# Mixing of experts: half of the scaling from DVE to ACT, the adding of tiles from DVE to PE, and new order tables

## The chip, the cores and the metric

One Trainium2 chip, 8 cores. Each core works on 4 of the 32 sequences by itself; no core talks to another. The metric is the device time of the slowest core, in microseconds. The kernel before takes 592.6 us (median of 3 runs, 591.2 to 593.6).

## The reference

Eight blocks in a row, each added to a residual `x` of 32 sequences x 256 tokens x 128 channels, all in float32: attention with capped scores (a), a LoRA mixture (f), a second attention (b), f again, a delta-rule recurrence (d, s, r), a block called ffn (g1), a gated linear recurrence (h), and ffn again (g2). The change concerns the end of ffn, which runs twice (L1_ffn):

```
h2 = _rmsnorm(x, gamma2)
gate = jax.nn.softmax(h2 @ Wg + bg, axis=-1)
combined = jnp.einsum('btd,edf,bte->btf', h2, We, gate)
return x + combined
```

There are E = 8 experts, each with a 128 x 128 matrix; every token takes all eight, weighted by its gates.

## The kernel before, in words

The 4 sequences of a core are 4 "lanes". A lane's 256 tokens are two tiles (TT = 2) of 128 tokens. `program` (L1443 on) strings a lane's layers together as a generator for each engine; at each `yield` the engine may go over to another lane. Which lane comes next is set by hand-written strings of digits, `ORDER`, one for each engine: the n-th digit says whose next piece is emitted. So each engine has one fixed queue, worked through in order, and the 4 lanes meet only through semaphores. Lanes have their own buffers (`bands_0` to `bands_3`, `arena_0`, ...; the trace leaves the numbers out) and 2 of the 8 PSUM banks each.

`g_layer` is ffn. Its end, called mixing here, runs 8 times (4 lanes x g1, g2). It has four rounds r = 0 to 3; a round is one tile and four of the eight experts (r = 0, 1 are tile 0, r = 2, 3 are tile 1):

- PE multiplies the 128 tokens of the tile with four expert matrices, one 128 x 512 result, into the lane's second PSUM bank (L1191). The bank holds one round, so PE first waits for the scaling of the round before (`wait_gated`).
- DVE scales the four 128 x 128 blocks by the tokens' gates and writes them to SBUF, into `gated` (L1323), for every r, because `GATED_ON_DVE` is (0, 1, 2, 3). The code for the same on ACT is there (four activations with a scale for each token), and not used.
- After the second round of a tile DVE adds the two rounds' blocks (L1329, "joined").
- PE then multiplies the four summed blocks with the identity matrix (L1206), which turns them to channels x tokens (in g1; in g2 it is left in token order) and adds them up in PSUM. In g2 the residual is added in the same way ahead of them (L1201).

A float32 matmul is recorded as two passes, so one call counts twice in the trace's x. Ahead of the mixing, g_layer computes attention over heads token by token: products on DVE (L1114, L1124), sums of them on PE (L1161, L1171), a halving on DVE (L1294), and norms on ACT. `h_layer` lies between g1 and g2. ACT loads a table (L242) whenever the set of functions changes.

The main lines:

```
GATED_ON_DVE = (0, 1, 2, 3)                                    # L48
e.tensor_tensor(gated[:, r, :, :], ps[:, BANK + 1, :]...       # L1323, DVE, scales a round
e.tensor_tensor(gated[:, r - 1, :, :], gated[:, r - 1, :, :], gated[:, r, :, :], ALU.add)   # L1329, DVE
ins = e.matmul(token_tile, block, other, ...)                  # L1206, PE, turns and adds one block
```

Of the kernel before, what the change touches and what calls it, by code (L numbers as in the profile page):

```python
# [26 lines left out]
P = 128  # L27
# [20 lines left out]
GATED_ON_DVE = (0, 1, 2, 3)  # L48
# [38 lines left out]
def once(names):  # L87
# [6 lines left out]
    pe=("01010123200100123113022132230303003121001201200000102012010200000231111100120012220020223101100111103212"  # L94
        "31223121111222231111320101220123332222223100233210323010101221002103333313233123323333333232320300000000"
        "00000100111331101110110310310311031010320000203202130221020221002012202102120201010111111020011120121210"
        "21032311323030323123232332321332023321110232022013231320032210322131302003332231030213132133233131232133"
        "33321211211323322230000303002222233000003000301030110301003010301010301111330133031011212221012101211101"
        "22021212212212102320123123232221212032123323212332133123332023300301233032033230321301330131100013322033"
        "02130102330013312111200012101213321323232201123210203322100333022223300013101323113223111232332031100002"  # L100
        "0232033211031303103101310332211221200323112332132123223232333333"),
    act=("01011020100102301201313221322320200333010013012012010012012020120021010120032121213112312312312123230011"
        "23012211002230031312302020102211333303032331212333332023300003030300100101100101013011311120021212102100"
        "22020212222113020323013200321100303011330202003313211322313122131131112112232302203233222322321333132033"
        "33033300303002031111131112202222220100002333311333131102000232200020100110000013313231012203102011111121"
        "22222222221131330123222333333333330010033303211111322222303313323"),
    dve=("01230100010110010100210011311220232011222333322223333303210021012331201012102110002001000301111101122220"
        "00222221101200003120101013111212323220000000000000010010031023101323113231323132121313111111113332232222"
        "22322222232232323232300033033030303030303033030333333310110001011110111112021201102002002020100202020200"
        "20122000111230111312302211131111111111310330302333230212300203000222222200220233122202220010233311001111"  # L110
        "33310302331113013133333313233023331121223222112222211223120020013302200033020320332332113113310131131030"
        "10103020232020022220031032023302113101131011110000031132331132323212233222123302001212110123022333332330"
        "33022033232201131312123220000121301000133323320200213113301311013101001302013220203220032102121201213031"
        "313113331313231321222222122322323332333333333"),
    pool=("0210011223330011220000100130301111222112223322333333"),
    sp=("00001111222233330000111102222133233300001010111212222233333310021233"))
# [46 lines left out]
    dve_joined=[("g1_joined", TT), ("g2_joined", TT)],  # L163
# [12 lines left out]
def build(nc, x_in, weights, columns, rows, consts, out):  # L176
# [11 lines left out]
    with ctx:  # L188
# [60 lines left out]
        def lane_of(lane):  # L249
# [11 lines left out]
            def sem(signal):  # L261
                return semaphore_of[signal]
# [841 lines left out]
            def g_layer(e, eng, L, ready):  # L1104
# [24 lines left out]
                def wait_gated(r):  # L1129
                    on_dve = sum(i <= r for i in GATED_ON_DVE)  # L1130
                    if r in GATED_ON_DVE:
                        e.wait_ge(*after(L + "scaled", on_dve))
                    else:
                        e.wait_ge(*after(L + "gated", r + 1 - on_dve))

                if eng == "pe":
# [45 lines left out]
                    ins.then_inc(sem(L + "logits"), 1)  # L1182
                    for r in range(2 * TT + 1):
                        yield 40 + 1.5 * r
                        if r < 2 * TT:
                            t, quad = divmod(r, 2)
                            if r == 0:
                                e.wait_ge(*after(L + "e0"))
                            else:
                                wait_gated(r - 1)  # L1190
                            e.matmul(ps[:, BANK + 1, :], xn[:, t * P:(t + 1) * P], W("g_e", quad * 4 * P, (quad + 1) * 4 * P), start=True, stop=True)\  # L1191
                                .then_inc(sem(L + "experts"), 1)
                        if r and r % 2 == 0:
                            yield 41.3 + 1.5 * r
                            t = r // 2 - 1
                            e.wait_ge(*after(L + "joined", t + 1))
                            token_tile = half(0)[:, t * P:(t + 1) * P]
                            if L == "g2_":
                                if t == 0:
                                    e.wait_ge(*after("g2_sum"))  # L1200
                                e.matmul(token_tile, x[:, t * P:(t + 1) * P], K("ident"), start=(t == 0), stop=False, skip_group_check=True)  # L1201
                            for n in range(4):
                                block, other = gated[:, 2 * t, n, :], K("ident")
                                if L == "g2_":
                                    block, other = other, block
                                ins = e.matmul(token_tile, block, other, start=(L == "g1_" and t == 0 and n == 0), stop=(n == 3),  # L1206
                                               skip_group_check=True)
# [30 lines left out]
                if eng == "dve":  # L1238
# [77 lines left out]
                    for r in range(2 * TT):  # L1316
                        k = sum(i < r for i in GATED_ON_DVE)
                        if r in GATED_ON_DVE:
                            yield 41 + 1.5 * r
                            if k == 0:  # L1320
                                e.wait_ge(*after(L + "gate"))
                            e.wait_ge(*after(L + "experts", r + 1))
                            e.tensor_tensor(gated[:, r, :, :], ps[:, BANK + 1, :].rearrange("p (e f) -> p e f", e=4),  # L1323
                                            small[:, 3, 4 * r:4 * r + 4].unsqueeze(2).broadcast_to([P, 4, P]), ALU.mult).then_inc(sem(L + "scaled"), 1)
# [312 lines left out]
```

## Time and profile before

| what | us |
|---|---|
| median of 3 runs | 592.6 |
| the profiled execution, its own time | 593.3 |
| its span on the slowest core (core 2) | 591.5 |
| spans of the 8 cores | 582.3 to 591.5 |
| busy: PE, DVE, ACT, POOL | 488.5, 406.6, 290.2, 68.3 |
| chain that ended last, by engine | PE 35%, DVE 25%, ACT 18%, DMA 13%, issue 6% |

The chain that ended last is followed back from the last instruction: each step is what released the one after it, or the instruction ahead of it on its engine. Engines overlap, so busy times don't add up to the span. PE's busy time is that of matmuls with modelled ends; PEld is its row of weight loads.

### The profile page before, as it was taken

What the parts mean: (1) busy time and instruction counts of PE and PEld (TensorE: products, weight loads), DVE (VectorE), ACT (ScalarE), POOL (GpSimd) and SP (SyncE); (2) the same over time, 40 slices, a digit from 0 to 9 for tenths busy, and PEclk for the clock granted to TensorE, in tenths of its full rate; (3) what the DMA queues carried; (4) which work ended last, traced back from release to release, by engine and by line L of the source; (5) the groups of instructions that cost most, each with busy time, mean ns of one, the idle gap of its engine ahead of it and who ended that gap; (6) DMA issues with size and microseconds to landing.
All of it is one profiled execution on the core that took longest, in us unless ns stands there. A gap on an engine that the chain in (4) does not pass through costs nothing.

```text
span 591.5 us, 15260 instructions; the slowest of 8 cores (582.3 to 591.5 us)
## 1 busy us (share of the span) xinstructions
PE 488.5 (83%) x6648; PEld 327.4 (55%) x6648; DVE 406.6 (69%) x925; ACT 290.2 (49%) x566; POOL 68.3 (12%) x60
## 2 busy tenths in 40 slices
PE   5857779957797989777678798899998997998985
PEld 2423445633443445455457566676766675886663
DVE  4783345879673835775527437599979599999974
ACT  2569999841566586641231031112367796642020
POOL 8130000110156443100000000000000000000000
PEclk9967989996799999995956587899998999899999
DMA  8554000081405001202101100000000000000001
GB/s 186 185 136 99 2 1 2 21 172 31 101 2 110 2 4 21 37 6 41 22 4 23 21 3 3 2 3 1 1 0 0 2 1 1 0 1 2 0 1 35
DMA packets 34015, 18.98 MB, mean 32 GB/s; under 512 B 19164, under 2 KB 32668, under 8 KB 33244
## 3 DMA queue, kind: packets, MB, share of 16 engines
q1 hardware_dynamic: 33948, 18.00, 13.8%
q8 instruction: 52, 0.85, 0.6%
q14 instruction: 15, 0.12, 0.1%
HBM read 11.18 MB, written 6.72 MB: 30 GB/s over the span
## 4 chain that ended last, share of the span: by engine, by line
PE 35%; DVE 25%; ACT 18%; DMA 13%; issue 6%; SPq 2%; POOL 1%; DVEq 0%; ACTq 0%; POOLq 0%
PE ps L1161 6%; PE ps L906 5%; DVE bands L1124 4%; DMA bands<-q_out 4%; PE ps L486 3%; ACT arena L502 3%; ACT arena L509 2%; PE ps L1191 2%; ACT L242 2%; DVE bands L1294 2%; PE ps L1171 2%; DMA gram_out<-arena 2%; PE ps L347 2%; PE ps L456 2%; DVE bands L1114 2%
## 5 line engine op out<-in xcount | busy, mean ns | idle before, releaser
L1161 PE MATMUL ps<-bands,const_sb 128*128 128x256 f32 x256 | 68.4, 421 | 4.2 <-DVE bands L1114 4.2
L456 PE MATMUL ps<-bands 128*128 128x256 bf16 (+1 forms) x256 | 45.9, 280 | 22.5 <-ACT arena L502 11.3
L1161 PEld LDWEIGHTS ps<-bands,const_sb 128*128 128x128 f32 x256 | 53.0, 211 | 15.5 <-DVE bands L1114 5.6
L511 ACT ACTIVATE arena<-ps,eps 128x512 f32<-128x512 f32 x64 | 42.0, 683 | 27.0 <-PE ps L456 26.8
L800 DVE TENSOR_REDUCE arena<-ps 128x2 f32<-128x512 f32 x64 | 41.4, 685 | 13.8 <-PE ps L753 13.2
L906 PE MATMUL ps<-arena,bands 32*32 32x16 f32 (+1 forms) x1984 | 36.3, 207 | 17.0 <-issue 10.0
L906 PEld LDWEIGHTS ps<-arena,bands 32*32 32x32 f32 x1984 | 29.2, 131 | 33.8 <-issue 24.8
L822 POOL TENSOR_TENSOR arena<-arena 128x512 f32<-128x512 f32 x32 | 40.4, 1282 | 54.0 <-PE ps L486 41.7
L456 PEld LDWEIGHTS ps<-bands 128*128 128x128 bf16 x256 | 18.7, 102 | 48.7 <-ACT arena L502 20.1
L1191 PE MATMUL ps<-w_sb,arena 128*128 128x512 f32 x64 | 34.7, 625 | 4.9 <-DVE bands L1323 3.2
L636 DVE TENSOR_TENSOR arena<-arena,const_sb 128x1024 f32<-128x1024 f32 x16 | 19.3, 1223 | 26.6 <-ACT arena L509 26.6
L984 DVE COPY arena<-ps 128x32 f32<-128x32 f32 x60 | 11.0, 186 | 37.6 <-PE ps L906 37.4
L1124 DVE TENSOR_TENSOR bands<-VX,ps 128x2048 f32<-128x2048 f32 x16 | 36.5, 2281 | 0.2
L486 PE MATMUL ps<-arena,VX 128*32 128x256 f32 (+1 forms) x512 | 35.1, 377 | 1.7 <-DVE arena L636 1.5
L1114 DVE TENSOR_TENSOR bands<-arena,ps 128x2048 f32<-128x2048 f32 x16 | 35.8, 2282 | 0.6 <-PE ps L1153 0.4
L1171 PEld LDWEIGHTS ps<-const_sb,bands 128*128 128x128 f32 x256 | 31.6, 192 | 4.3 <-issue 1.9
L347 PE MATMUL ps<-arena,const_sb 128*128 128x256 f32 x88 | 31.9, 452 | 2.5 <-ACT arena L367 1.6
L1171 PE MATMUL ps<-const_sb,bands 128*128 128x128 f32 x256 | 32.9, 277 | 1.0 <-DVE bands L1294 1.0
L753 PE MATMUL ps<-bands 128*128 128x256 bf16 x128 | 26.4, 306 | 7.9 <-DVE arena L800 4.0
L502 ACT ACTIVATE arena<-ps 128x384 f32<-128x384 f32 x64 | 28.0, 513 | 3.8 <-PE ps L456 3.5
L906 PE MATMUL ps<-bands 32*32 32x32 f32 (+1 forms) x1504 | 25.5, 223 | 4.1 <-issue 3.8
L1323 DVE TENSOR_TENSOR bands<-ps,small 128x512 f32<-128x512 f32 x32 | 22.0, 686 | 8.5 <-PE ps L1191 8.4
(268 smaller groups left out, 968.2 us busy)
## 6 DMA issues: line engine op xcount, KB each, us to landing
bands<-q_out SPq DMA_DIRECT2D x8, 384.0 KB, 5.5
w_sb<-weights_dram SPq DMA_DIRECT2D x1, 2284.0 KB, 16.1
q_out<-arena SPq DMA_DIRECT2D x8, 192.0 KB, 2.2
bands<-k_out SPq DMA_DIRECT2D x4, 384.0 KB, 5.8
q_out<-arena SPq DMA_DIRECT2D x8, 128.0 KB, 2.2
const_sb<-consts_dram SPq DMA_DIRECT2D x1, 768.0 KB, 9.7
k_out<-arena SPq DMA_DIRECT2D x4, 192.0 KB, 2.3
const_sb<-consts_dram SPq DMA_DIRECT2D x1, 592.0 KB, 8.6
```

The source lines that it names most:

```text
L347: pe.matmul(half(3), K("mean"), sq, start=True, stop=True).then_inc(sem(ph + "variance"), 1)
L456: ins = pe.matmul(ps[:, BANK, t * SEQ:(t + 1) * SEQ - lo], KX[:, hk, t * P:(t + 1) * P], QX[:, h, lo:SEQ], start=True, stop=True)
L486: ins = pe.matmul(ps[STRIP * g:STRIP * (g + 1), BANK + 1, (where - 2) * SEQ + lo:(where - 1) * SEQ], lhs, rhs, start=(i == 0 and t == 0 an ...
L502: act.activation(PR[:, n % RING, 0:width], scores, ACT.Tanh, scale=scale / CAP).then_inc(sem(L + "capped"), 1)
L511: act.activation(PR[:, n % RING, 0:width], scores, ACT.Exp, scale=scale, bias=ZERO)\
L800: e.tensor_reduce(neg_max[:, :, n], ps[:, BANK + n % 2, :].rearrange("p (t k) -> p t k", t=TT), AX_X, ALU.max, negate=True).then_inc(sem(" ...
L906: ins = pe.matmul(out[two], lhs[two], rhs[two], skip_group_check=True, **flags)
L1114: return eng_.tensor_tensor(products[t].rearrange("p (d h g) -> p d h g", h=HEADS, g=HEADS), q_tok[:, t].rearrange("p h d -> p d h").unsqu ...
L1124: return eng_.tensor_tensor(products[t].rearrange("p (g h d) -> p g h d", g=HEADS, h=HEADS), scores[:, t].rearrange("p h g -> p g h").unsq ...
L1161: ins = e.matmul(half(t), K("ident"), products[t][:, d * SEQ:(d + 1) * SEQ], start=(k == 0 and d == 0), stop=(d == HD - 1), skip_group_che ...
L1171: ins = e.matmul(half(1)[:, t * P:(t + 1) * P], products[t][:, n * P:(n + 1) * P], K("ident"), start=(t == 0 and n == 0), stop=(n == sums ...
L1191: e.matmul(ps[:, BANK + 1, :], xn[:, t * P:(t + 1) * P], W("g_e", quad * 4 * P, (quad + 1) * 4 * P), start=True, stop=True)\
```

## The change

`GATED_ON_DVE` becomes (1, 3): rounds 0 and 2 are scaled by ACT (four activations each), rounds 1 and 3 by DVE. The adding on DVE and its signal `joined` go; PE turns and adds the four blocks of every round, 8 for each tile and no longer 4, each round's blocks behind the next round's expert matmul. All five order tables are new, from their first digits on, so that pieces of all layers move, not of the mixing alone.

```diff
-GATED_ON_DVE = (0, 1, 2, 3)
+GATED_ON_DVE = (1, 3)
...
-    act=("01011020100102301201313221322320200333010013012012010012012020120021010120032121213112312312312123230011"
+    act=("00101210011232001012012133222323003330130100120120101001201201201001201203011001230121231132323223232"
...
-    dve_joined=[("g1_joined", TT), ("g2_joined", TT)],
...
-                        if r and r % 2 == 0:
-                            yield 41.3 + 1.5 * r
-                            t = r // 2 - 1
-                            e.wait_ge(*after(L + "joined", t + 1))
+                        if r:
+                            yield 40 + 1.5 * r
+                            if r == 2 * TT:
+                                wait_gated(r - 1)
+                            t = (r - 1) // 2
                             token_tile = half(0)[:, t * P:(t + 1) * P]
-                            if L == "g2_":
-                                if t == 0:
+                            if L == "g2_" and r % 2 == 1:
+                                if r == 1:
                                     e.wait_ge(*after("g2_sum"))
...
                             for n in range(4):
-                                block, other = gated[:, 2 * t, n, :], K("ident")
+                                block, other = gated[:, r - 1, n, :], K("ident")
...
-                    for r in range(2 * TT):
-                        k = sum(i < r for i in GATED_ON_DVE)
-                        if r in GATED_ON_DVE:
-                            yield 41 + 1.5 * r
...
-                        if r % 2:
-                            yield 41.9 + 1.5 * r
-                            wait_gated(r - 1)
-                            wait_gated(r)
-                            e.tensor_tensor(gated[:, r - 1, :, :], gated[:, r - 1, :, :], gated[:, r, :, :], ALU.add).then_inc(sem(L + "joined"), 1)
+                    for k, r in enumerate(GATED_ON_DVE):
+                        yield 41 + 1.5 * r
```

PE's queue at the end of the program, lane 3's mixing in g2 (names with _3; the residual is x_3). Before:

```order
L1191 MATMUL ps<-w_sb,arena_3 128x512
L1201 MATMUL ps<-const_sb,x_2 128x128
L1206 MATMUL ps<-bands_2,const_sb 128x128 x4
L1191 MATMUL ps<-w_sb,arena_3 128x512 x2
L1201 MATMUL ps<-const_sb,x_3 128x128
L1206 MATMUL ps<-bands_3,const_sb 128x128 x4
L1191 MATMUL ps<-w_sb,arena_3 128x512
L1201 MATMUL ps<-const_sb,x_3 128x128
L1206 MATMUL ps<-bands_3,const_sb 128x128 x4
```

Now (the expert matmul is L1190 here):

```order
L1190 MATMUL ps<-w_sb,arena_3 128x512
L1201 MATMUL ps<-const_sb,x_2 128x128
L1206 MATMUL ps<-bands_2,const_sb 128x128 x8
L1190 MATMUL ps<-w_sb,arena_3 128x512
L1201 MATMUL ps<-const_sb,x_3 128x128
L1206 MATMUL ps<-bands_3,const_sb 128x128 x4
L1190 MATMUL ps<-w_sb,arena_3 128x512
L1206 MATMUL ps<-bands_3,const_sb 128x128 x4
L1190 MATMUL ps<-w_sb,arena_3 128x512
L1201 MATMUL ps<-const_sb,x_3 128x128
L1206 MATMUL ps<-bands_3,const_sb 128x128 x8
```

The blocks of a round are turned between the expert matmuls, and twice as many of them. ACT's queue at the end of the program, before (norms of lane 3, and the copies of the results, L1431):

```order
L1220 ACTIVATE arena_3<-ps 128x256
L1431 ACTIVATE x1_0<-ps 128x256
L356 ACTIVATE arena_3<-x1_3 128x256
L360 ACTIVATE arena_3<-ps,eps 128x256
L1431 ACTIVATE x1_1<-ps 128x256
L361 ACTIVATE arena_3<-arena_3,eps 128x256
L1225 ACTIVATE small_3<-small_3,eps 128x16
L1431 ACTIVATE x1_2<-ps 128x256
L1431 ACTIVATE x1_3<-ps 128x256
```

Now (L1235 scales a round, L1424 copies a result):

```order
L1235 ACTIVATE bands_2<-ps,eps,small_2 128x128 x4
L355 ACTIVATE arena_3<-x1_3 128x256
L1424 ACTIVATE x1_1<-ps 128x256
L359 ACTIVATE arena_3<-ps,eps 128x256
L360 ACTIVATE arena_3<-arena_3,eps 128x256
L1235 ACTIVATE bands_2<-ps,eps,small_2 128x128 x4
L1225 ACTIVATE small_3<-small_3,eps 128x16
L1235 ACTIVATE bands_3<-ps,eps,small_3 128x128 x4
L1424 ACTIVATE x1_2<-ps 128x256
L1235 ACTIVATE bands_3<-ps,eps,small_3 128x128 x4
L1424 ACTIVATE x1_3<-ps 128x256
```

Lane 3's norm and gates now share ACT with lane 2's rounds. Far ahead of that, in the first attention, ACT's queue where lanes 0 to 2 invert their sums (L518, L519) between the scores of others (L502). Before:

```order
L242 ACT_TABLE_LOAD
L518 ACTIVATE arena_0<-ps,eps 128x256
L519 ACTIVATE arena_0<-arena_0,eps 128x256
L518 ACTIVATE arena_1<-ps,eps 128x256
L519 ACTIVATE arena_1<-arena_1,eps 128x256
L242 ACT_TABLE_LOAD
L502 ACTIVATE arena_2<-ps 128x384
L502 ACTIVATE arena_3<-ps 128x384
```

Now:

```order
L241 ACT_TABLE_LOAD
L517 ACTIVATE arena_0<-ps,eps 128x256
L518 ACTIVATE arena_0<-arena_0,eps 128x256
L241 ACT_TABLE_LOAD
L501 ACTIVATE arena_1<-ps 128x384
L501 ACTIVATE arena_2<-ps 128x384
```

Lane 0 inverts alone now, and lane 1 is behind it. Over the whole program ACT has 17 table loads and had 19; the two that go lie in the first attention.

## Rows read from the trace of the kernel before

**Rows 1.** Page: the span, and busy time of each engine.
```profile
span 591.5 us, 15260 instructions; the slowest of 8 cores (582.3 to 591.5 us)
...
PE 488.5 (83%) x6648; PEld 327.4 (55%) x6648; DVE 406.6 (69%) x925; ACT 290.2 (49%) x566; POOL 68.3 (12%) x60
```
**Rows 2.** Stretches: start:end and length, busy us of each engine (instructions), granted clock, DMA.
```profile
0.00:140.00 140.00, 102.91 (x874) 58.30 (x874) 86.17 (x221) 98.80 (x183) 25.23 (x24) 0.92 0.36 87
140.00:260.00 120.00, 102.79 (x1321) 54.01 (x1325) 77.26 (x224) 73.59 (x148) 43.10 (x36) 0.92 0.18 36
260.00:400.00 140.00, 113.54 (x3549) 87.32 (x3549) 80.75 (x209) 28.18 (x63) 0.00 (x0) 0.73 0.08 13
400.00:592.00 192.00, 169.29 (x912) 127.75 (x910) 162.41 (x275) 89.67 (x172) 0.00 (x0) 0.98 0.01 3
```
**Rows 3.** Chain that ended last, 400 to 592 us, by line; then 575 to 592 us.
```profile
by line: DVE bands L1124 10.4%; PE ps L1161 8.3%; PE ps L1191 7.4%; DVE bands L1323 5.2%; DVE bands L1294 5.0%; PE ps L1171 4.8%; issue 4.2%; DVE bands L1114 3.5%; PE ps L1206 2.9%; PE ps L1354 2.8%; ACT L242 2.7%; PE ps L347 2.1%; PE ps L1
...
by line: PE ps L1191 26.1%; PE ps L1206 15.8%; DVE bands L1323 12.2%; PE ps L1201 5.5%; DVE bands L1329 4.1%; ACT x L1431 3.9%; DVE arena L384 2.9%; ACT arena L360 2.8%; PE ps L347 2.6%; ACT arena L361 2.4%; issue 2.1%; DVE x L1302 2.0%; DV
```
**Rows 4.** Instruction groups of the mixing: busy us, mean ns, idle before.
```profile
L1323 DVE TENSOR_TENSOR bands<-ps,small 128x512 f32<-128x512 f32 x32 | 22.0, 686 | 8.5 <-PE ps L1191 8.4
L1329 DVE TENSOR_TENSOR bands<-bands 128x512 f32<-128x512 f32 x16 | 11.0, 684 | 0.7
L1191 PE MATMUL ps<-w_sb,arena 128*128 128x512 f32 x64 | 34.7, 625 | 4.9 <-DVE bands L1323 3.2 <-DVE small L1310 1.6
L1206 PE MATMUL ps<-const_sb,bands 128*128 128x128 f32 x64 | 8.8, 280 | 1.3 <-DVE bands L1329 1.3
L1206 PE MATMUL ps<-bands,const_sb 128*128 128x128 f32 x64 | 8.5, 275 | 0.0
```
**Rows 5.** Instruction groups of ACT, near the new activations in form.
```profile
L242 ACT ACT_TABLE_LOAD x19 | 24.4, 1283 | 2.3 <-PE ps L1354 0.8 <-PEq L1630 0.7 <-DVE VX L1280 0.5
L361 ACT ACTIVATE arena<-arena,eps 128x256 f32<-128x256 f32 x32 | 16.1, 505 | 0.8
L360 ACT ACTIVATE arena<-ps,eps 128x256 f32<-128x256 f32 x32 | 15.0, 468 | 18.6 <-PE ps L347 18.4
L1384 ACT ACTIVATE bands<-bands,eps,decay 96x256 f32<-96x256 f32 x8 | 4.3, 591 | 0.1
L1398 ACT ACTIVATE bands<-bands,eps 96x512 f32<-96x512 f32 x4 | 2.9, 722 | 0.1
```
**Rows 6.** Time line of ACT: one such pair, start, us.
```profile
443.58 1.07 ACT L1384 ACTIVATE bands<-bands,eps,decay 96x256 f32<-96x256 f32 x2
```
**Rows 7.** Chain that ended last, in order of time, lane 3's last two rounds: start, us.
```profile
580.11 0.89 PE ps L1206 x8
581.01 0.88 PE ps L1191 x2
581.89 0.02 issue
581.91 0.70 DVE bands L1323
582.61 0.04 issue
582.65 1.12 PE ps L1191 x2
...
585.79 0.70 DVE bands L1323
...
586.59 0.70 DVE bands L1329
...
588.75 0.38 ACT x L1431
```
**Rows 8.** Chain in order of time: first and last of six table loads, first attention.
```profile
83.12 1.28 ACT L242
...
119.01 1.28 ACT L242
```
**Rows 9.** The expert matmul by its line: min/median/max ns, first and last start us.
```profile
L1191 PE MATMUL ps<-w_sb,arena x64: 590/592/1061, 402.8 to 585.2; 128*128 128x512 f32 x64
```

More of the change, by code:

```diff
@@ L93 @@
 ORDER = dict(
[L94 to L101, printed above, removed]
@@ L107 @@
[L107 to L114, printed above, removed]
@@ new lines @@
+    act=("00101210011232001012012133222323003330130100120120101001201201201001201201203011001230121231132323223232"
+        "33232233010133001333330012102031312232013301122331212233322000300300000100001010101111121120212012321212"
+        "30213002312320302323131232032030131010000302213100300322211122113131111312132321320232202222233323133333"
+        "33321320030000003111111112222022221033030303330320101113010021202123202030031321010003003123021211111112"
+        "031030131022223221222212133313303233232332313303200001013110201222132123133233233"),
@@ new lines @@
+    dve=("01230101001010211000001002012121212311222323232323333333301021001002132320100013000000031210100123111110"
+        "13010200322020101212323232333123312131131121000000000002002333020010202102011211232121311311111131313131"
+        "32222222222222232233223333333232333333333000000000000100110010001112111212100112000000012002020120200202"
+        "12302313201032113032323333301321211011311111111111133220120222223222222322023022002000020331033033333103"
+        "33303331303331131001112100212110111212013222232112232223112223313322030003130202030320303230113113111011"
+        "30301020103302020232223021223203131303131313101312331000002212222221323321333033323111110302030122222003"
+        "10110313333221120201002102030230323020301111221213312130113012020202020201323330333130131312131122221222"
+        "3123333333233"),
@@ L118 @@
+    pool=("0123001122330011220303000011001122113221132233223333"),
+    sp=("00010112122233330000111120222333312300001001112122123223333300112233"))
 PE_ONCE = """
@@ L1127, in value_products @@
                         v_tok[:, t].rearrange("p d g -> p g d").unsqueeze(2).broadcast_to([P, HEADS, HEADS, HD]), ALU.mult)
-                def wait_gated(r):
-                    on_dve = sum(i <= r for i in GATED_ON_DVE)
-                    if r in GATED_ON_DVE:
-                        e.wait_ge(*after(L + "scaled", on_dve))
-                    else:
-                        e.wait_ge(*after(L + "gated", r + 1 - on_dve))
                 if eng == "pe":
@@ L1182, in g_layer, with wait_gated @@
                     ins.then_inc(sem(L + "logits"), 1)
+                    def wait_gated(r):
+                        on_dve = sum(i <= r for i in GATED_ON_DVE)
+                        if r in GATED_ON_DVE:
+                            e.wait_ge(*after(L + "scaled", on_dve))
+                        else:
+                            e.wait_ge(*after(L + "gated", r + 1 - on_dve))
                     for r in range(2 * TT + 1):
@@ L1315, in g_layer @@
                     e.tensor_tensor(tile(3), tile(2), by_token(stat[:, 2, :]), ALU.mult).then_inc(sem(L + "gate"), 1)
-                    for r in range(2 * TT):
-                        k = sum(i < r for i in GATED_ON_DVE)
-                        if r in GATED_ON_DVE:
-                            yield 41 + 1.5 * r
[L1320 to L1324, printed above, removed]
-                        if r % 2:
-                            yield 41.9 + 1.5 * r
-                            wait_gated(r - 1)
-                            wait_gated(r)
-                            e.tensor_tensor(gated[:, r - 1, :, :], gated[:, r - 1, :, :], gated[:, r, :, :], ALU.add).then_inc(sem(L + "joined"), 1)
+                    for k, r in enumerate(GATED_ON_DVE):
+                        yield 41 + 1.5 * r
+                        if k == 0:
+                            e.wait_ge(*after(L + "gate"))
+                        e.wait_ge(*after(L + "experts", r + 1))
+                        e.tensor_tensor(gated[:, r, :, :], ps[:, BANK + 1, :].rearrange("p (e f) -> p e f", e=4),
+                                        small[:, 3, 4 * r:4 * r + 4].unsqueeze(2).broadcast_to([P, 4, P]), ALU.mult).then_inc(sem(L + "scaled"), 1)
                     if L == "g2_":
```

20 lines of the change are left out of this document (11 added, 9 removed).

## The prediction

> **What bounds the kernel now.** I read the page first: PE is the fullest engine of the span, DVE next, ACT half busy [rows 1]. Such shares are means over very different stages, so I cut the span in four [rows 2]. Up to 140 us ACT leads with 98.8 of 140 us busy: the first attention. From 260 to 400 us, with the recurrence's small matmuls, the granted clock is 0.73, that is, TensorE sits at 1.2 GHz for a good part of it and at 2.4 GHz for the rest. All eight mixings lie in the last stretch, 400 to 592 us: PE 169.3 of 192 us (88%), DVE 162.4 (85%), ACT 89.7 (47%), clock 0.98. So the mixing sits where two engines are nearly full and the third has room. The reader should see there that no single engine is the wall: PE has 22.7 us idle, DVE 29.6.
>
> Next I read the chain of waits for that stretch [rows 3]. It changes over between DVE (L1124, L1323, L1294, L1114) and PE (L1161, L1191, L1171, L1206) all the time. Of the 192 us the scaling on DVE (L1323) holds 5.2%, which is 10.0 us, and turning and adding on PE (L1206) holds 2.9%, which is 5.6 us. At the very end, 575 to 592 us, nearly everything is mixing: expert matmuls 26.1%, turning 15.8%, scaling 12.2%, joining 4.1%.
>
> The groups give the sizes [rows 4]: 32 scalings of 686 ns, 22.0 us busy; 16 joins of 684 ns, 11.0 us; 128 passes of turning, 8.8 + 8.5 = 17.3 us busy.
>
> From these I take two rates, used below. A scaling is on the chain for 10.0 of 22.0 us, 0.45 of its busy time; turning for 5.6 of 17.3, 0.32. Taking them as the price of like work that is added or removed at the same place is my choice; the ends, 0 and 1, are kept for the range.
>
> **The change part by part.**
>
> *A, DVE loses work.* Half of the scalings go, 11.0 us, and all joins, 11.0 us: 22.0 us busy. At 0.45 that is 22.0 x 0.45 = **-9.9 us**. Bounds: 0, if PE or ACT is late anyway, and -22.0. PE's wait for the scaling ahead of the next expert matmul (3.2 us in all) and for the join ahead of the turning (1.3 us) [rows 4] are part of it. When they go, what is late next is the ACT round, term C.
>
> *B, PE gains work.* Turning doubles: 16 more groups of four blocks, 128 more passes, 17.3 us busy by the same rows. At 0.32: **+5.6 us**. The rest is to disappear in PE's 22.7 us of idle time. Bounds: 0, if all of it falls into waits for scaling, because a round is turned while the next one is scaled; and +17.3, if PE has no usable hole.
>
> *C, ACT gains work.* The trace has no activation of 128 x 128 with a scale and a bias from memory, so I bound it. From above: 96 x 256 with both, 591 ns. From below: 128 x 256 without a scale from memory, out of PSUM, 468 ns, which still has twice the columns [rows 5]. Going from 256 to 512 columns costs 722 - 505 = 217 ns, so 128 columns less are 108 ns less; out of PSUM costs 468 - 505 = -37 ns. 591 - 108 - 37 = 446 ns. Two activations in a row took 1.07 us where one takes 0.59 [rows 6], so a follower starts about 0.11 us before its forerunner ends. A round is then 0.45 + 3 x 0.34 = 1.47 us (an estimate from these rows) where DVE took 0.69. Sixteen rounds are 23.5 us; on the chain as often as the scalings that they replace, 0.45: **+10.6 us**. Bounds: 0, since ACT has 102 us idle in the stretch, and +23.5. Queued behind a round on ACT are norms and copies of other lanes: the new order has lane 3's square, logarithm and exponential (L355 to L360) behind a round of lane 2 and ahead of its next one. PE's norm matmul and then DVE wait for these, so a round that starts late costs two lanes.
>
> The Trainium skill, "ScalarE: Activation LUTs", What ACT_TABLE_LOAD costs, has 186 ns plus 0.833 ns a column plus 93 ns for each operand from memory, followers overlapping by 93 ns; by that such an activation is 479 ns, a round 1.64 us, and this term +11.8 in place of +10.6.
>
> *D, the order.* ACT has two table loads fewer, of 1283 ns [rows 5]. Six loads of the first attention stand on the chain [rows 8], in a stage where ACT leads [rows 2]. So I count both: 2 x 1.28 = **-2.6 us**. Bounds: 0 and -2.6. What else the new tables do to the first 400 us I set at 0 in the sum, since the work there is the same, and price it as a rival. The queues of POOL and SP are reordered too; in the last stretch POOL has no work and DMA is at 0.01 [rows 2].
>
> *The end of the program* is inside A to C. There nothing covers lane 3: its two ACT rounds are 2 x (1.47 - 0.69) = 1.6 us longer, and the last join, 0.70 us on the chain [rows 7], goes. The turning of the last round is eight passes as before. So the tail alone is 0.9 us longer.
>
> **Sum:** -9.9 + 5.6 + 10.6 - 2.6 = **+3.7 us**. The profiled execution took 593.3 us (span 591.5 and 1.8 around it), which gives 597.0; it lies 0.7 above the median of 592.6, so I forecast **596.3 us**. The mixing itself is +6.3; the order's table loads take some back.
>
> **The rivals.**
>
> *1. PE has room, DVE was the limit: faster.* Mechanism: at L1191 and L1206 PE waits for DVE; with 22 us less on DVE the long products (L1124, L1114) and the halving (L1294), 18.9% of the chain [rows 3], come earlier, and both the turning and the ACT rounds lie beside them. Then B and C are 0: 592.6 - 9.9 - 2.6 = **580.1 us**. It decides if PE's real load is well under its busy row. For it: weight loads fill only 127.8 of 192 us, 67% [rows 2], and ACT is idle for half of the stretch. Against it: the chain is on PE about as often as on DVE, and a round on ACT is twice as long as on DVE, in a place where PE may not overwrite the bank before it is done.
>
> The Trainium skill, "Perfetto Trace Analysis", Identifying the Most-Contended Engine, says that matmul busy share is no good measure of how full TensorE is, and to go by weight loads; by that rule PE has a third of the stretch left and this rival would come true. The rows do show the gap, 88% against 67%, but not which of the two a new matmul meets.
>
> *2. PE becomes the wall: clearly slower.* With 17.3 us more PE would be busy 186.6 of 192 us, 97%; it never held more than 88% over the stretch. From the point where PE is late at most expert matmuls, DVE's gain only turns into idle time. A is then 0, and C too, since ACT works beside PE: 592.6 + 17.3 - 2.6 = **607.3 us**.
>
> *3. The order ahead of the mixing decides, not the mixing.* From 260 to 400 us PE is busy 113.5 us at a clock of 0.73. Another mix of lanes there can give more or fewer big matmuls between the recurrence's small ones. At 0.65 (my bound) PE's work there would take 113.5 x (0.73/0.65 - 1) = 14.0 us more; at 0.80 it takes 9.9 us less: **610 or 586 us** with the sum above. For it: every table differs from its first digits on. Against it: the instructions are the same, and lanes still follow each other in the same manner.
>
> **How the numbers follow.** Forecast 0.4, with 590 to 603 us as its own range (half of B or C more or less); rival 1 0.2; rival 2 0.2; rival 3 0.2, half on each side. What a measurement of this kernel can tell from no change is about 0.5%, 3.0 us: below 589.6 is faster, above 595.6 slower. Faster: most of rival 1 and half of rival 3, with a little of the forecast's low end, 0.25. Slower: rival 2, the other half of rival 3, and a bit over half of the forecast, 0.55. The same: 0.2. The range 584 to 609 us leaves out the better half of rival 1 and the worst ends of rivals 2 and 3, 0.2 together.
>
> **What would show it.** In the profile after: the DVE scaling at x16 and 11.0 us, no join, the turning at x256 and some 34.6 us, a new ACT group at x64 with about 446 ns, 17 table loads. For A to C: in the last stretch PE at 91 to 95% busy, DVE at 70 to 75%, and in the chain ACT scaling where DVE scaling stood, with PE's waits ahead of L1190 put down to ACT. Rival 1 shows as a last stretch that is shorter, with DVE still at 80% or more; rival 2 as PE at 95% and more with hardly a wait for ACT. Rival 3 shows as a shift of the time at which the first expert matmul starts, now 402.8 us [rows 9], with a last stretch of unchanged length. I am wrong on C if a round takes under 1.2 us or ACT never releases PE, wrong on D if the first attention ends no earlier, and wrong on the whole if the time before the first expert matmul moves by more than the time behind it.

## The result and the profile after

The changed kernel takes 609.65 us (median of 4 runs, 607.79 to 610.31), the kernel before in the same series 591.9 us (4 runs, 591.03 to 593.6). The ratio is 1.0291 [1.0256, 1.0326]: slower by 2.9%. That is the forecast direction, but 17 us and not 4, and 0.65 us above the top of the range. Some runs fall into a slower state, with a lower granted clock on one half of the cores; medians and ratios in this document are of the other runs alone, of which e7 has two.

The page of the changed kernel: span, and busy time of each engine, to be read beside [rows 1].

```profile
span 606.0 us, 15528 instructions; the slowest of 8 cores (596.9 to 606.0 us)
...
PE 505.0 (83%) x6776; PEld 342.7 (57%) x6776; DVE 385.8 (64%) x893; ACT 309.3 (51%) x628; POOL 65.2 (11%) x60
```

DVE lost 20.8 us and PE gained 128 passes, as the diff says. The stretches of the changed kernel, in the columns of [rows 2], with its last 15 us as a stretch of their own:

```profile
0.00:140.00 140.00, 104.29 (x858) 55.65 (x858) 76.55 (x217) 99.18 (x188) 22.31 (x24) 0.89 0.36 86
140.00:260.00 120.00, 104.11 (x1175) 52.98 (x1177) 86.22 (x227) 70.96 (x142) 42.85 (x36) 0.93 0.19 37
260.00:400.00 140.00, 107.25 (x3695) 84.16 (x3681) 72.58 (x198) 26.12 (x57) 0.00 (x0) 0.70 0.08 13
400.00:592.00 192.00, 178.76 (x1019) 142.04 (x1020) 147.83 (x248) 108.99 (x230) 0.00 (x0) 0.96 0.01 2
592.00:607.00 15.00, 10.62 (x64) 7.84 (x63) 2.62 (x7) 4.08 (x11) 0.00 (x0) 0.99 0.06 17
```

Two things changed. From 400 to 592 us PE is at 93% (88% before) and DVE at 77% (85%; 70 to 75% was forecast): the mixing did roughly what it was to do. But from 260 to 400 us, where the diff changes no instruction, DVE did 72.6 us of work and no longer 80.8, PE 107.3 and no longer 113.5, at a clock of 0.70 for 0.73 (over the eight cores, 0.67 to 0.73 for 0.73 to 0.80). Work that used to be done by then is done later. In the median of the eight cores DVE has done 187.2 us of work by 300 us before and 187.7 now, but by 400 us 249.8 and 235.9: the work goes missing in those 100 us. The expert matmul and the new activation by their lines (columns of [rows 9]) say how much later:

```profile
L1190 PE MATMUL ps<-w_sb,arena x64: 590/592/697, 415.9 to 600.7; 128*128 128x512 f32 x64
...
L1235 ACT ACTIVATE bands<-ps,eps,small x64: 439/456/470, 417.0 to 599.7; 128x128 f32<-128x128 f32 x64
```

The first expert matmul starts at 415.9 us and not at 402.8: 13.1 us later. From there to the span's end it is 606.0 - 415.9 = 190.1 us, before 591.5 - 402.8 = 188.7: only 1.4 us more. The core of the page before was the latest of its eight at this point. In the median of the eight cores the first expert matmul starts at 396.9 us before and at 414.7 now, 17.8 us later, and the time from there to the end is 188.4 and 187.7. No instruction that the mixing gained has run by then, so this delay comes from the new tables. The groups of the changed kernel that answer to [rows 4] and [rows 5], in the same columns:

```profile
L1235 ACT ACTIVATE bands<-ps,eps,small 128x128 f32<-128x128 f32 x64 | 23.9, 454 | 17.8 <-PE ps L1190 13.1 <-DVE small L1315 4.6
L1321 DVE TENSOR_TENSOR bands<-ps,small 128x512 f32<-128x512 f32 x16 | 11.0, 687 | 15.0 <-PE ps L1190 15.0
L1190 PE MATMUL ps<-w_sb,arena 128*128 128x512 f32 x64 | 33.3, 604 | 1.4 <-ACT bands L1235 1.3
L1206 PE MATMUL ps<-const_sb,bands 128*128 128x128 f32 x128 | 17.0, 276 | 0.0
L1206 PE MATMUL ps<-bands,const_sb 128*128 128x128 f32 x128 | 16.4, 275 | 0.0
L241 ACT ACT_TABLE_LOAD x17 | 21.8, 1283 | 3.3 <-PE ps L455 1.4 <-PE ps L485 0.9 <-PEq L1623 0.7
```

The sizes are about the forecast ones: scaling on DVE halved, turning doubled, 454 ns for the activation. The surprise stands behind the second bar: PE waits for ACT for 1.3 us ahead of its expert matmuls, less than it waited for DVE before (3.2). At the very end there is still no cover. The chain that ended last, 590 to 607 us, by line:

```profile
by line: PE ps L1190 28.5%; PE ps L1206 26.4%; ACT bands L1235 17.1%; PE ps L1201 3.9%; ACT arena L360 3.0%; ACT x L1424 2.3%; issue 0.8%
```

and ACT's time line has the length of a round, four activations in a row:

```profile
417.00 1.50 ACT L1235 ACTIVATE bands<-ps,eps,small 128x128 f32<-128x128 f32 x4 [0.30 <-PE ps L1190]
```

### The profile page after: what moved, and what is told of

Same layout as the page of the kernel before. It is cut to its first block, busy times and chain, and to the rows that moved or that the text cites. A ratio compares the mean times of both kernels' runs of the same rounds, so it can differ in the third digit from the quotient of the medians.

```text
span 606.0 us, 15528 instructions; the slowest of 8 cores (596.9 to 606.0 us)
## 1 busy us (share of the span) xinstructions
PE 505.0 (83%) x6776; PEld 342.7 (57%) x6776; DVE 385.8 (64%) x893; ACT 309.3 (51%) x628; POOL 65.2 (11%) x60
## 4 chain that ended last, share of the span: by engine, by line
PE 42%; DVE 19%; ACT 18%; DMA 11%; issue 7%; SPq 2%; POOL 0%; ACTq 0%; DVEq 0%
PE ps L1153 7%; PE ps L905 6%; PE ps L485 4%; DMA bands<-q_out 4%; PE ps L1190 3%; PE ps L1206 3%; DVE bands L1123 3%; PE ps L455 3%; DVE bands L1113 3%; ACT L241 3%; ACT arena L501 2%; PE ps L346 2%; DVE arena L799 2%; PE ps L1163 2%; ACT bands L1235 2%
## 5 line engine op out<-in xcount | busy, mean ns | idle before, releaser
L1153 PE MATMUL ps<-bands,const_sb 128*128 128x256 f32 x256 | 66.4, 412 | 3.7 <-DVE bands L1113 3.6
L1153 PEld LDWEIGHTS ps<-bands,const_sb 128*128 128x128 f32 x256 | 51.4, 207 | 13.6 <-DVE bands L1113 5.3
L905 PE MATMUL ps<-arena,bands 32*32 32x32 f32 (+1 forms) x1984 | 36.7, 208 | 16.1 <-issue 12.5
L905 PE MATMUL ps<-bands 32*32 32x32 f32 (+1 forms) x1504 | 28.1, 236 | 13.5 <-issue 12.6
L1190 PE MATMUL ps<-w_sb,arena 128*128 128x512 f32 x64 | 33.3, 604 | 1.4 <-ACT bands L1235 1.3
L983 DVE COPY arena<-ps 128x32 f32<-128x32 f32 x60 | 10.7, 186 | 36.9 <-PE ps L905 36.7
L905 PEld LDWEIGHTS ps<-bands 32*32 32x32 f32 x1504 | 24.7, 135 | 16.0 <-issue 15.4
L1235 ACT ACTIVATE bands<-ps,eps,small 128x128 f32<-128x128 f32 x64 | 23.9, 454 | 17.8 <-PE ps L1190 13.1
```

Source lines behind the costliest of these rows:

```text
L905: ins = pe.matmul(out[two], lhs[two], rhs[two], skip_group_check=True, **flags)
L1153: ins = e.matmul(half(t), K("ident"), products[t][:, d * SEQ:(d + 1) * SEQ], start=(k == 0 and d == 0), stop=(d == HD - 1), skip_group_che ...
```

## The experiments

The change has two parts: what the mixing does, and how the tables lay out all the rest. The experiments take one part at a time. Where an experiment has work that its order has no digits for, these were put in by hand: a round on ACT at the time at which DVE scaled it, and the other way round; an added turning right behind the next expert matmul. What such placing costs by itself no run tells; e7 and e8, where pieces only drop out, are free of it. Microseconds in the ladder and the steps below are differences of two ratios x 592; a sum or difference of two has the root of the squares of their half intervals as its own.

### The parts one by one (e1 to e4)

e1 has the new tables and the mixing of before. e2 to e4 keep the tables of before except for the mixing's own digits. Their edits (e2 has both, e3 the first, e4 the second; e1 only changes the tables):

```diff
-GATED_ON_DVE = (0, 1, 2, 3)
+GATED_ON_DVE = (1, 3)
...
-                            e.wait_ge(*after(L + "joined", t + 1))
...
-                                block, other = gated[:, 2 * t, n, :], K("ident")
+                                block, other = gated[:, r - 1, n, :], K("ident")
...
-                            e.tensor_tensor(gated[:, r - 1, :, :], gated[:, r - 1, :, :], gated[:, r, :, :], ALU.add).then_inc(sem(L + "joined"), 1)
```

Expected of e1, the order alone:

> The kernel before in its mixing (DVE scales all rounds and joins, PE turns four blocks a tile), with the new order tables; the digits of ACT's rounds become DVE's at the time at which the trace of the changed kernel has them. Theory PE (the doubled turning fills PE): the order is worth little, 589 to 596 us. Theory order (the new order of all layers loses it, in the recurrence and the stage behind it): 600 to 610 us. Theory ACT (rounds on ACT are slow): 589 to 596 us.

Of e2, the whole new mixing in the old order:

> The changed mixing (ACT scales rounds 0 and 2, no join, PE turns eight blocks a tile) in the order of the kernel before; a round on ACT stands where DVE's scaling stood in time, the added turning right behind the next expert matmul. Theory PE: 604 to 612 us. Theory ACT: 600 to 610 us. Theory order: 590 to 598 us.

Of e3, two rounds on ACT, the join kept:

> Order of the kernel before, ACT scales rounds 0 and 2, DVE rounds 1 and 3, the join on DVE is kept and PE turns four blocks a tile as before. Theory PE: 590 to 596 us. Theory ACT: 600 to 606 us. Theory order: 590 to 595 us.

Of e4, no join and the doubled turning, DVE scales all:

> Order of the kernel before, DVE scales all rounds, no join, PE turns eight blocks a tile. Theory PE: 604 to 610 us, as much as the whole change. Theory ACT: 588 to 596 us. Theory order: 588 to 596 us.

| run | median us | ratio to before |
|---|---|---|
| e1 | 613.01 | 1.0381 [1.0339, 1.0422] |
| e2 | 611.06 | 1.0345 [1.0314, 1.0376] |
| e3 | 602.02 | 1.0201 [1.0157, 1.0244] |
| e4 | 596.71 | 1.0102 [1.0071, 1.0133] |

e3 came into the band of the theory that rounds on ACT are slow. e1 and e2 lie 3 and 1 us above the bands of the theories that named them (order, ACT), and e2 also inside the band of PE; e4 is 0.7 us above the band of ACT and order and 7 us below that of PE. Each order is slow with the other's mixing, slower even than the change itself. So "order" and "mixing" don't add up: a table that suits one mixing does not suit the other. In the old order the new mixing costs 20 us, of which ACT's rounds are most (14.4 us from e4 to e2). PE's waits in e2, 400 to 610 us (line waited at, what for, us in total, times, longest):

```profile
PE ps L1190 <- ACT bands L1235: 7.8, 10, 1.7
```

That was the wait I had forecast; in the changed kernel, with the new tables, it is 1.3 us.

### What the terms are worth (e5, e6)

e5 takes the 16 scalings of rounds 0 and 2 and all joins off DVE and gives them to nobody: term A by itself. e6 is e3 with one of the four activations of a round.

```diff
-                            e.wait_ge(*after(L + "joined", t + 1))
+                            wait_gated(r - 1)
...
-                        for n in range(4):
+                        for n in range(1):
```

> Order of the kernel before. Left out: the scaling of rounds 0 and 2 and the joins, so DVE loses the 22 us that the change takes from it and no other engine gets anything; PE turns only the blocks of rounds 1 and 3. If term A of the prediction is right (22 us of DVE are worth 9.9): 579 to 584 us. Rival (PE and the lanes' own chains hold the stage, DVE's time is not what ends last): 587 to 592 us.

> As the run with ACT alone (order before, ACT takes rounds 0 and 2, join kept), but ACT scales one block of four in its rounds, 0.46 us instead of 1.50; three blocks are left out. If it is the length of a round on ACT that costs: back to 589 to 594 us. If it is the place in ACT's queue behind norms of other lanes: 597 to 602 us.

e5 took 585.34 us, ratio 0.9901 [0.987, 0.9931]: -5.9 ± 1.8 us, between the two bands, where A was forecast at -9.9. So 0.27 of the 22.0 us busy counted, not 0.45. e6 took 590.95, ratio 0.9997 [0.9968, 1.0026]: 12 us less than e3. So most of what a round on ACT costs comes from its length. The hand-over is not free for certain: e6 also takes 11.0 us of scaling from DVE, worth some 3 us at the rate of e5 (an estimate), and that much could hide in it. The group in e6:

```profile
L1235 ACT ACTIVATE bands<-ps,eps,small 128x128 f32<-128x128 f32 x16 | 7.2, 452 | 8.8 <-PE ps L1191 6.9 <-DVE small L1315 1.9
```

### The same work in both orders (e7, e8, e17, e18, e12)

To price an order, the work that is laid out differently must be the same. e7 and e8 leave out all scaling and joining, in the old and the new order. e17 and e18 are these with the doubled turning. e12 is e4's mixing in the new order.

```diff
-                            else:
-                                wait_gated(r - 1)
...
-                            e.wait_ge(*after(L + "joined", t + 1))
...
-                            e.tensor_tensor(gated[:, r, :, :], ps[:, BANK + 1, :].rearrange("p (e f) -> p e f", e=4),
```

> Order of the kernel before with all scaling and all joins left out; PE multiplies and turns as before, and waits for neither. It is the base for the next run. Theory PE or the lanes' chains: 583 to 590 us. Theory DVE: 572 to 580 us.

> The same kernel without any scaling or join, in the new order. If the new order loses by itself, ahead of the mixing or in how lanes are laid over each other: 8 to 18 us above the run in the old order. If the order is worth the same and was only disturbed by the pieces put into it: within 3 us of it.

> The changed kernel in its own order, but DVE scales all rounds in place of ACT, at the time at which ACT's rounds stood; no join, PE turns eight blocks a tile. If the length of a round on ACT costs as much here as in the old order (10.9 us with DVE's relief in it): 597 to 602 us. If the new order hides it, since its tables were made for it: 606 to 612 us.

> Order of before; all scaling and joins left out as in e7, so the turned blocks hold old data, and PE turns and adds the blocks of every round (x256, 17 us busy more than e7). Theory (turning costs about a third to a half of its busy time where DVE holds nothing in the mixing): 589 to 592 us. Rival (PE has room once DVE is out of the mixing): 583 to 586 us. Rival (PE is full): 598 to 601 us.

> The same work as e17, laid out by the new tables (scaling pieces taken out, the doubled turning where these tables have it). Theory (the layout itself costs 10 to 13 us, whatever the mixing): 10 to 13 us above e17, with the granted clock from 300 to 400 us lower by about 0.08 and DVE busy there 12 us less. Rival (the tables pay once they meet the turning that they were made for): within 4 us of e17. Rival (the gap between e7 and e8 was scatter of e7): within 4 us of e17, with equal clocks.

The medians are 581.12 (e7), 593.08 (e8), 605.77 (e12), 593.25 (e17) and 601.89 us (e18). The ratios to the kernel before, as a ladder, each row with more work than the one above it, the last with two rounds moved to ACT:

| the mixing | old order | new order | new less old, us |
|---|---|---|---|
| no scaling, no joins | e7 0.9842 [0.9764, 0.9919] | e8 1.0060 [1.0019, 1.0101] | 12.9 ± 5.2 |
| with the doubled turning | e17 1.0040 [1.0013, 1.0068] | e18 1.0178 [1.0143, 1.0213] | 8.2 ± 2.6 |
| and DVE scales all four rounds | e4 1.0102 | e12 1.0237 [1.0198, 1.0277] | 8.0 ± 3.0 |
| ACT takes two of them: the changed mixing | e2 1.0345 | after 1.0291 | -3.2 ± 2.8 |

Down to the third row the new layout costs 8 to 13 us. With the mixing of before it costs more, 22.6 ± 2.5 us (e1), and with the changed mixing it gains 3.2: the price of the order depends on the mixing that it meets. The rival by which the tables would pay once they met the turning that they were made for is out, though e18 lies 8.2 us above e17 and not the 10 to 13 of my expectation. From the third row to the fourth the old order loses (1.0345 - 1.0102) x 592 = 14.4 ± 2.6 us to ACT's rounds, the new order 3.2 ± 3.1. So with the new tables ACT's rounds cost about 11 us less, and the tables pay 8 to 13 us elsewhere for it. Three runs missed their bands narrowly: e12 (606 to 612 if the new order hides the rounds), e7 (583 to 590) and e17 (589 to 592). Doubling the turning (e17, e18 less e7, e8) cost 11.7 ± 4.9 us in the old order and 7.0 ± 3.2 in the new one, of 17.3 us busy.

Where the layout loses is seen from 300 to 400 us. e17, then e18, the columns of [rows 2]:

```profile
300.00:400.00 100.00, 84.51 (x2352) 65.58 (x2352) 60.75 (x134) 19.28 (x42) 0.00 (x0) 0.80 0.05 9
```

```profile
300.00:400.00 100.00, 81.16 (x2495) 63.38 (x2486) 47.49 (x115) 15.44 (x34) 0.00 (x0) 0.71 0.03 7
```

Over the eight cores DVE did 61 to 65 us of work there in e17 and 47 to 51 in e18, while by 300 us e18 was not behind (185.7 and 189.8 us in the median); the clock was 0.76 to 0.86 and 0.70 to 0.78. The other pairs read alike: e7 0.81 to 0.85 and e8 0.72 to 0.77, before 0.74 to 0.85 and after 0.70 to 0.77. Which work is missing, the group of PE's sums over heads (ffn) in the same 100 us says; e17, then e18:

```profile
L1160 PE MATMUL ps<-bands,const_sb 128*128 128x256 f32 x96 | 27.4, 438 | 0.4 <-DVE bands L1113 0.4
```

```profile
L1160 PE MATMUL ps<-bands,const_sb 128*128 128x256 f32 x78 | 22.9, 451 | 0.6 <-DVE bands L1113 0.6
```

18 passes fewer, and each 3% longer. The expert matmul by its line, e17, then e18:

```profile
L1188 PE MATMUL ps<-w_sb,arena x64: 590/592/697, 399.1 to 584.2; 128*128 128x512 f32 x64
```

```profile
L1188 PE MATMUL ps<-w_sb,arena x64: 590/592/676, 416.5 to 595.9; 128*128 128x512 f32 x64
```

17.4 us later at its first start, 11.7 at its last. The same for every pair with equal work, as medians of the eight cores, in us:

| the mixing | first expert matmul, old order | new order | from there to the end, old order | new order |
|---|---|---|---|---|
| of before (before, e1) | 396.9 | 410.8 | 188.4 | 196.9 |
| no scaling (e7, e8) | 396.0 | 411.1 | 179.6 | 175.2 |
| doubled turning (e17, e18) | 396.3 | 412.3 | 190.5 | 184.8 |
| DVE scales all (e4, e12) | 397.5 | 412.0 | 194.7 | 187.6 |
| changed (e2, after) | 397.8 | 414.7 | 206.5 | 187.7 |

Ahead of the mixing the new tables cost 14 to 17 us in every pair, whatever comes behind. Behind it they give back 4 to 7 us where ACT scales nothing, 19 us where it scales two rounds, and lose 8.5 with the mixing of before.

The lanes show what moved. When each lane's first activation of the recurrence (L1050, on ACT) and its first matmul of the first ffn (L343) start on the slowest core, in us:

| lane | recurrence, e7 | recurrence, e8 | first ffn, e7 | first ffn, e8 |
|---|---|---|---|---|
| 0 | 219 | 227 | 306 | 316 |
| 1 | 239 | 246 | 346 | 352 |
| 2 | 257 | 262 | 365 | 378 |
| 3 | 296 | 281 | 411 | 408 |

The new tables bring the last lane forward by 15 us and set the first three back by 5 to 8. The four recurrences lie closer together, and the first three lanes come 6 to 13 us later to the ffn, whose large products fill DVE and PE beside the recurrences of the others. 8 us of lane 0's delay are there before its recurrence begins. The recurrence as a whole starts 6 us later and ends 1.3 us earlier. Its largest group by its line, before, then after:

```profile
L906 PE MATMUL ps<-arena,bands x1984: 177/209/258, 222.8 to 402.6; 32*32 32x16 f32 x105, 32*32 32x32 f32 x94
```

```profile
L905 PE MATMUL ps<-arena,bands x1984: 171/209/259, 229.0 to 401.3; 32*32 32x16 f32 x100, 32*32 32x32 f32 x99
```

### Shifting and splicing orders (e9 to e11, e13 to e16): nothing learned on the cause

These were to tell whether the distance of the lanes makes the loss. e9 to e11 splice one order's part up to the recurrence to the other's rest (e11 with the whole mixing of before, the others without scaling). e13 and e14 move lane 0 forward by 8 us or lane 3 back by 15 us in e8's order, e15 both, e16 is the mirror image in e7's. Every lane keeps its own sequence; only the interleaving is sorted anew by start times from the trace. SP's table in e13 (the other four change alike):

```diff
-    sp=("00010112122233330000111120222333312300001001112122123223333300112233"))
+    sp=("00010112122233330000111102222333312300000011112122123223333300112233"))
```

> No scaling and no join, as in the two runs without them. Each lane's steps up to the end of the block ahead of the recurrence stand in the new order, those from the recurrence on in the old one. If the new order loses from the recurrence on (lanes side by side there, TensorE longer at 1.2 GHz): 580 to 586 us, as the run in the old order. If it loses ahead of the recurrence: 590 to 596 us.

> The other way round: up to the end of the block ahead of the recurrence in the old order, from there on in the new one, no scaling and no join. If the new order loses from the recurrence on: 590 to 598 us. If it loses ahead of it: 580 to 586 us.

> The kernel before with its own mixing, complete; up to the end of the block ahead of the recurrence in the new order, with its two table loads fewer, then in the old one. If the table loads are worth 2.6 us as term D has it: 586 to 590 us. If nothing of it reaches the end: 590 to 593 us.

> No scaling and no join, new order, but each engine's queue is sorted anew with lane 0's steps from the second attention on put 8 us earlier than the trace has them (lane 0 enters the first ffn 10 us later in the new order than in the old one). If lane 0's lateness carries the new order's 10 us: 585 to 590 us. If not, or if any moving of lanes costs more than it gives: 594 us or more.

> As the run above, but lane 3 put 15 us later from the second attention on, where the old order has it, and lane 0 left alone. If four recurrences side by side, at 1.2 GHz, are what costs: 586 to 591 us, and less time at the lower clock between 300 and 400 us. If not: 594 us or more.

> Both moves: the lanes stand as far apart as in the old order. If the distance of the lanes is the cause: 583 to 588 us. If any moving of lanes costs by itself: 596 us or more.

> The mirror in the old order, no scaling and no join: lane 0 put 8 us later and lane 3 15 us earlier from the second attention on, as close as in the new order. If the distance of the lanes is the cause: 592 to 598 us, with some 50 us at the lower clock between 300 and 400 us where the old order has 34. If any moving costs by itself, this and the run above lose about the same.

| run | median us | ratio to before |
|---|---|---|
| e9 new early part, old rest | 675.28 | 1.1396 [1.1352, 1.1439] |
| e10 old early part, new rest | 645.25 | 1.0873 [1.0816, 1.0929] |
| e11 as e9, mixing of before | 690.61 | 1.1682 [1.1641, 1.1723] |
| e13 lane 0 forward | 667.27 | 1.1278 [1.1234, 1.1321] |
| e14 lane 3 back | 681.84 | 1.1521 [1.1467, 1.1575] |
| e15 both | 703.19 | 1.1881 [1.1835, 1.1927] |
| e16 mirror image in the old order | 714.73 | 1.2084 [1.2012, 1.2155] |

e9 to e11 and e16 missed by far. e13 to e15 came out on the side of "any moving costs by itself", but a bound of 594 or 596 us or more had not meant 667 to 703. In e13 a lane moved by 8 us costs 72 us. 396 of PE's 792 digits change, and PE waits at many new places: for the states of the recurrence (L983) 17.2 us in place of e8's 4.5. That the sorting by itself does this was not tested, as no run sorts without moving a lane. PE's waits in e13, the whole span, columns as above:

```profile
PE ps L905 <- DVE arena L983: 17.2, 17, 3.1
PE ps L905 <- issue: 14.3, 12, 2.2
PE ps L455 <- ACT arena L501: 13.1, 13, 3.4
PE ps L752 <- DVE arena L799: 8.5, 19, 1.2
```

A loss of 50 us or more hides an effect of 10. So these runs say how finely such tables are fitted, and nothing on why the new layout is slower.

## Why the prediction missed

The sum took the order and the mixing as terms that add up, and they don't. The 17.2 us fall into three steps, but how they fall depends on what is changed first: the order ahead of ACT's rounds (before, e4, e12, after) or behind them (before, e4, e2, after). The forecast of each step comes from the prediction's own terms:

| step | forecast, us | measured, order first | measured, order last |
|---|---|---|---|
| turning for joins (B and half of A: 5.6 - 5.0) | +0.6 | +6.0 ± 1.8 | +6.0 ± 1.8 |
| two rounds from DVE to ACT (C and half of A: 10.6 - 5.0) | +5.6 | +3.2 ± 3.1 | +14.4 ± 2.6 |
| the order (D) | -2.6 | +8.0 ± 3.0 | -3.2 ± 2.8 |
| sum | +3.7 | +17.2 | +17.2 |

By the second path alone D would look right and C too small. The time ahead of the mixing decides between them, since no part of A, B or C can act there.

**D failed: "What else the new tables do to the first 400 us I set at 0 in the sum, since the work there is the same".** The first expert matmul starts 17.8 us later (median of the cores), 14 to 17 us in every pair with equal work, and that is as much as the whole program lost; the time behind it is the same as before (187.7 for 188.4 us), because there the new tables about make up for what the new mixing costs in the old order (206.5). So the sign that I had set for being wrong on the whole came true: the time ahead of the first expert matmul moved by more than the time behind it. The rival that the order decides ahead of the mixing gave 610 us on its slower side, and that is about what came, by its sign too. Its mechanism was right only in part; that the number fits so well is luck. The clock from 260 to 400 us fell to 0.70 on the slowest core, not to 0.65, and PE's busy time there did not grow; it fell by 6.3 us, because passes of the ffn were missing. My reason against it, that lanes still follow each other in the same manner, was wrong: lane 3 enters the recurrence 39 us behind lane 2 in e7 and 19 us behind it in e8. The direction, slower, came out for this reason and not for the forecast one.

The part of D that was priced shows no gain either. Two loads went, and the first attention did end earlier. Its scores, before, then after:

```profile
L502 ACT ACTIVATE arena<-ps x64: 470/492/631, 36.5 to 116.6; 128x384 f32<-128x384 f32 x64
```

```profile
L501 ACT ACTIVATE arena<-ps x64: 468/492/570, 38.2 to 105.6; 128x384 f32<-128x384 f32 x64
```

But the chain up to 140 us holds seven table loads before and after, 6.4% of it both times, and at the recurrence the first three lanes are late (by 5 to 8 us in e8): that the last lane's scores end sooner did not help them. "Wrong on D if the first attention ends no earlier" was a bad sign to set.

**A was too large by rate.** A share on the chain of 0.45 was taken for what removed work gives back; e5 measured 0.27. **B was too small by rate.** e4 gives 6.0 us with the joins gone; with A's measured rate these are 11.0 x 0.27 = 3.0, so the turning cost about 9.0 of 17.3 us busy, 0.52 (an estimate), and e17 and e18 put it at 0.68 ± 0.28 and 0.40 ± 0.18. I had 0.32. Both errors go the same way: the chain shows which engine ended last before, and PE, already at 88%, was the dearer place for work. That reason is argued from the shares; the rates are measured.

The Trainium skill, "Perfetto Trace Analysis", Identifying the Most-Contended Engine, says to judge TensorE's headroom by its share of peak FLOPs and by its weight loads and not by matmul busy share; that spoke for the first rival, room on PE. Weight loads filled 127.8 of 192 us before and 142.0 after, 74%, so by that measure there was room throughout. In the runs that room was not free: e4, e17 and e18 pay 0.4 to 0.7 of the added busy time, between none of it (rival 1) and all of it (rival 2), so neither row alone told the price.

**C was right in size per round and wrong in adding to the rest.** A round took 1.50 us against my 1.47, an activation 454 ns against 446. (The Trainium skill, "ScalarE: Activation LUTs", What ACT_TABLE_LOAD costs, gives a formula that makes it 479 ns and 1.64 us; the trace has less on both counts.) In the old order C came about as I meant it, dearer even: 14.4 us, and 7.8 us of PE waiting for ACT. In the new order it is 3.2 us and 1.3 us of waiting. That the tables put other lanes' matmuls into these waits is the likely reason, read from the tables and not tested by itself. I had looked at one place in which the new order queues lane 3's norms behind a round and took it for the rule. Of the signs that I set, "in the chain ACT scaling where DVE scaling stood" holds. The chain from 400 to 592 us gives ACT's rounds 4.6%, where DVE's scaling had 5.2%:

```profile
by line: PE ps L1153 10.1%; DVE bands L1123 9.1%; PE ps L1190 8.8%; PE ps L1206 7.5%; PE ps L1163 4.8%; DVE bands L1113 4.7%; ACT bands L1235 4.6%; PE ps L1347 4.0%; ACT L241 3.3%; DVE bands L1294 3.3%; PE ps L346 2.2%; issue 2.2%; PE ps L1
```

Of the last 17 us they have 17.1%. "PE's waits ahead of L1190 put down to ACT" hardly holds.

Rival 1 is out: the added work on PE was not free, and the last stretch is as long as before. Rival 2 is out as the main cause: PE is at 93% and not at 97%, and the turning cost 7 to 12 us and not its full 17.3.

Left open: by what chain of waits the new layout delays the mixing, and whether the lanes' distances do it. Shown is what is late (ffn of lanes 0 to 2), where work goes missing (300 to 400 us, less work on DVE, fewer head sums on PE) and that the granted clock is lower there on nearly every core. Which of these brings the others, the runs don't tell. No experiment beats the kernel before with the whole work done.

## What to carry to other kernels

When a change brings a new order table, price the table by itself: run the same work in both orders, best with the edited part left out, before any term of the edit is believed. An order table belongs to its work: the edit in the old table cost 20 us, the new table without the edit 23, both together 17. Compare, too, when the edited part first starts: a delay there can't come from the edit. And the share that an operation has on the chain is no rate for adding or removing like work: on the engine that is fuller it cost 0.4 to 0.7 of its busy time here, on the other it gave back 0.27.

## What was unexpected of the hardware

- The granted clock of a stretch depends on how lanes are laid side by side, on all cores, with not one matmul more or less in the program (one profiled execution of each). With the same 6648 passes, 300 to 400 us ran at 0.81 to 0.85 in e7 and 0.72 to 0.77 in e8. Between two levels, 1.2 and 2.4 GHz, the 0.82 of e7's slowest core means (1 - 0.82) / 0.5 = 36 of the 100 us at the lower one, the 0.73 of e8's means 54. PE was busy for 82 to 86 us of the 100 on every core in both. What PE did there differed, on the slowest cores: 2363 passes in e7 and 2459 in e8, of which the recurrence's small ones were 2164 and 2293.
- An activation of 128 x 128 float32 out of PSUM, with scale and bias from memory, took 439 to 470 ns, and four in a row 1.50 us, on ACT; DVE did the same four blocks in one instruction of 687 ns.
